# A transformer layer on eight cores: the first feed-forward bias written into PSUM by ScalarE instead of added by matmuls

### What is the reference?

```python
# x: (8, 4096, 1024); one batch element on each core
x = x + layernorm(linear_attention(layernorm(x), W_qkv, W_o))   # 16 heads of 64, chunks of 64
x = x + layernorm(ffn(layernorm(x)))

def qlinear(x, w, b):
    xq, sx = act_quant(x)      # per row: sx = 127 / max|x|, xq = round(x * sx)
    wq, sw = weight_quant(w)   # sw = 1 / mean|w|, wq in {-1, 0, 1}
    return einsum(xq, wq) / (sx * sw) + b

def ffn(x):                    # 1024 -> 4096 -> 1024
    h = layernorm(x) * gamma + beta
    h = gelu(qlinear(h, w1, b1))
    return qlinear(h, w2, b2)
```

### Which lines change?

ScalarE writes bias x `ss1` into each PSUM pair with an activation (Identity, scale `ss1`) before the slab's matmuls, which all accumulate (`start=False`, as before). The matmuls for the bias, the ninth chunk, the split of the bias and the sixteen small copies of it go. The bias is loaded once as a broadcast over the 128 partitions (2 MB) in the place of the K weights, when the last K projection is done; the weights' tile is split in three for that.

```diff
-    O_B1R = O_ONES + 512
-    O_ST = O_B1R + 2048
+    O_ST = O_ONES + 512
...
+    b1b = at("b1b", O_WQKV + 16384, [HID], F32)
...
-    xq1t = [at("xq1t0", O_LT, [1152], BF16), at("xq1t1", O_KSQ, [1152], BF16)]
-    xq1f = [at("xq1f0", O_WQT, [9, 128], BF16), at("xq1f1", O_H1F, [9, 128], BF16)]
+    xq1t = [at("xq1t0", O_LT, [1024], BF16), at("xq1t1", O_KSQ, [1024], BF16)]
+    xq1f = [at("xq1f0", O_WQT, [8, 128], BF16), at("xq1f1", O_H1F, [8, 128], BF16)]
...
             for s in slabs:
                 n = nF(t, s)
-                PE.wait_ge(s_fr[n % 3], before(n))
-                for h in range(2):
-                    b = 2 * s + h
-                    g = b % 4
-                    PE.matmul(half(n, h), lhsT=xf[32 * g:32 * g + 4, 8, :],
-                              rhs=b1r[32 * g:32 * g + 4, (b // 4) * 512:(b // 4) * 512 + 512],
-                              start=True, stop=False, tile_position=(32 * g, 0),
-                              skip_group_check=True)
-            for s in slabs:
-                n = nF(t, s)
+                PE.wait_ge(s_seed, 4 * t + s + 1)
                 for h in range(2):
...
-            srow = xq1t[p][:, 1024:1152].rearrange("p (g r) -> p g r", r=32)
-            V.tensor_copy(out=srow[:, :, 0:4:2], in_=ss1.unsqueeze(-1).broadcast_to([128, 4, 2]))
-            V.drain()
-            V.tensor_tensor(out=srow[:, :, 1:4:2], in0=ss1.unsqueeze(-1).broadcast_to([128, 4, 2]),
-                            in1=srow[:, :, 0:4:2], op=ALU.subtract)
+            V.drain()
             V.tensor_scalar(out=xq1t[p][:, 0:1024], in0=h4[:], scalar1=M32, scalar2=None,
                             op0=ALU.subtract)
             V.drain().then_inc(s_xq1, 1)
...
+        def seed(t, s):
+            n = nF(t, s)
+            if t == 0 and s == 0:
+                A.wait_ge(s_b1, 16)
+            A.wait_ge(s_xq1, t + 1)
+            A.wait_ge(s_fr[n % 3], before(n))
+            A.activation(out=pair(n)[:], in_=b1b[:, s * 1024:(s + 1) * 1024],
+                         func=AF.Identity, scale=c1(ss1, t % 2)).then_inc(s_seed, 1)
...
             if u == T:
                 gelu(0, 2)
+                seed(0, 3)
+                seed(1, 0)
         ln2_sd(T - 1)
         ln3_sd(T - 1)
+        seed(1, 1)
         gelu(0, 3)
+        seed(1, 2)
         for t in range(T + 1):
             if t >= 1:
                 ln5_sd(t - 1)
             if t + 1 < T:
                 gelu(t + 1, 0)
+                seed(t + 1, 3)
             if t >= 1:
                 zn(t - 1)
             if t + 1 < T:
                 for s in range(1, 4):
                     gelu(t + 1, s)
+                    if t + 2 < T:
+                        seed(t + 2, s - 1)
...
-        for g in range(4):
-            for r in range(4):
-                SP.dma_start(out=b1r[32 * g + r:32 * g + r + 1],
-                             in_=(b1hi, b1hi, b1lo, b1lo)[r][32 * g:32 * g + 1]
-                             ).then_inc(s_b1r, 16)
...
+            if k == 2:
+                GP.wait_ge(s_K, 2 * T)
+                GP.dma_start(out=b1b[:], in_=b1_h.partition_broadcast(128)).then_inc(s_b1, 16)
```

More of the change, by code:

```diff
@@ L71, in build @@
     O_ONES = O_MASK + 256
-    O_B1R = O_ONES + 512
-    O_ST = O_B1R + 2048
+    O_ST = O_ONES + 512
     assert O_ST + 2048 <= SB_BYTES
-    wqkv = at("wqkv", O_WQKV, [8, 3072], BF16)
+    wq = at("wq", O_WQKV, [8, 1024], BF16)
+    wk = at("wk", O_WQKV + 16384, [8, 1024], BF16)
+    wv = at("wv", O_WQKV + 32768, [8, 1024], BF16)
     wo = at("wo", O_WO, [8, 1024], BF16)
@@ L103, in build @@
     ones = at("ones", O_ONES, [128], F32)
-    b1r = at("b1r", O_B1R, [1024], BF16)
     st = at("st", O_ST, [512], F32)
     iid = at("iid", O_KSQ, [128], I32)
-    b1w = at("b1w", O_SC, [1024], F32)
-    b1hi = at("b1hi", O_Y, [1024], BF16)
-    b1lo = at("b1lo", O_SBD, [1024], BF16)
     wojk = at("wojk", O_Y, [1024], BF16)
     gsb = at("gsb", O_WQKV, [4096], F32)
-    xq2t = at("xq2t", O_WQKV + 16384, [4096], BF16)
-    xq2f = at("xq2f", O_WQKV + 24576, [2, 32, 128], BF16)
-    zb = at("zb", O_WQKV + 40960, [2, 1024], F32)
+    b1b = at("b1b", O_WQKV + 16384, [HID], F32)
+    xq2f = at("xq2f", O_WQKV + 32768, [2, 32, 128], BF16)
+    xq2t = at("xq2t", O_WO, [4096], BF16)
+    zb = at("zb", O_WO + 8192, [2, 1024], F32)
     gam = at("gam", O_PC, [1024], F32)
@@ L139, in build @@
     wm, wms, th, nth = cols(2), cols(2), cols(2), cols(2)
-    am1, dq1, s1, ss1 = cols(1), cols(2), cols(1), cols(1)
+    am1, dq1, s1, ss1 = cols(1), cols(2), cols(1), cols(2)
     amq, am2, dq2, s2 = cols(4), cols(1), cols(2), cols(1)
@@ L201, in build @@
     s_kc, s_osum, s_oc = sem("wk_centred"), sem("wo_summed"), sem("wo_centred")
-    s_b1 = sem("b1_loaded")
-    s_b1s = sem("b1_split")
-    s_b1r = sem("b1_rows")
+    s_b1, s_seed = sem("b1_loaded"), sem("b1_in_psum")
     s_cst, s_iota, s_S0 = sem("constants"), sem("iota"), sem("state_zero")
@@ L273, in pe_program, with proj @@
     def pe_program(PE):
-        def proj(u, n, c0, sem_done, halves=(0, 1)):
+        def proj(u, n, w, sem_done, halves=(0, 1)):
             hf = h1f[:, u % 2]
@@ L279, in proj @@
                 for kk in range(8):
-                    if u == 0 and c0 == 1024 and h == 0:
+                    if u == 0 and w is wk and h == 0:
                         PE.wait_ge(s_kc, kk + 1)
                     mi = PE.matmul(half(n, h), lhsT=hf[:, kk, :],
-                                   rhs=wqkv[:, kk, c0 + h * 512:c0 + (h + 1) * 512],
+                                   rhs=w[:, kk, h * 512:(h + 1) * 512],
                                    start=(kk == 0), stop=(kk == 7))
@@ L385, in pe_program @@
                 PE.wait_ge(s_h1tp[u % 2], 16 * (u // 2 + 1))
-                proj(u, nK(u), 1024, s_K)
+                proj(u, nK(u), wk, s_K)
             else:
@@ L389, in pe_program @@
                     PE.wait_ge(s_wtp[k], 16 * 2 * NWP // 4)
-                PE.wait_ge(s_b1r, 16 * 16)
                 ffn1(0, [0])
@@ L394, in pe_program @@
                     PE.wait_ge(s_qld, 16)
-                proj(u, nQ(u), 0, s_Q)
+                proj(u, nQ(u), wq, s_Q)
             else:
@@ L405, in pe_program @@
                     PE.wait_ge(s_vld, 16)
-                proj(u, nV(u), 2048, s_V, (0,))
+                proj(u, nV(u), wv, s_V, (0,))
             else:
@@ L413, in pe_program @@
             if u < T:
-                proj(u, nV(u), 2048, s_V, (1,))
+                proj(u, nV(u), wv, s_V, (1,))
             for k in range(2):
@@ L529, in front_a @@
                 V.wait_ge(s_gbl[1], 16)
-            if t < 2:
-                V.memset(xq1t[t][:, 1024:1152], 0.0)
             V.scalar_tensor_tensor(out=h4[:], in0=xs[:, t % 4], scalar=c1(mv3, 2 * t),
@@ L550, in front_b @@
             V.tensor_scalar(out=s1, in0=s1, scalar1=127.0, scalar2=None, op0=ALU.mult)
-            V.reciprocal(out=ss1, in_=c1(dq1, p))
+            V.reciprocal(out=c1(ss1, p), in_=c1(dq1, p))
             V.drain()
@@ L625, in dve_program @@
         V.memset(ones[:], 1.0)
-        V.memset(b1w[:], 0.0)
         V.drain().then_inc(s_cst, 1)
@@ L639, in dve_program @@
             V.drain()
-            V.tensor_tensor(out=wqkv[:, kk, 1024:2048].rearrange("p (h e) -> p h e", e=64),
+            V.tensor_tensor(out=wk[:, kk].rearrange("p (h e) -> p h e", e=64),
                             in0=kst[:, kk].rearrange("p (h e) -> p h e", e=64),
@@ L643, in dve_program @@
                             op=ALU.subtract).then_inc(s_kc, 1)
-        V.wait_ge(s_b1, 16 * 4)
-        V.tensor_copy(out=b1hi[:], in_=b1w[:])
-        V.drain()
-        V.tensor_tensor(out=b1lo[:], in0=b1w[:], in1=b1hi[:], op=ALU.subtract)
-        V.drain().then_inc(s_b1s, 1)
         for i in range(-1, T + 1):
@@ L668, in dve_program @@
                 if t == 0:
-                    V.wait_ge(s_b1r, 16 * 16)
                     V.memset(sbd[:], 0.0).then_inc(s_S0, 1)
@@ L826, in act_program @@
             else:
+                seed(0, 0)
+                seed(0, 1)
                 gelu(0, 0)
@@ L834, in act_program @@
             if t == 0:
-                A.wait_ge(s_b1r, 16 * 16)
                 for kk in range(8):
@@ L844, in act_program @@
                 gelu(0, 1)
+                seed(0, 2)
             now = [p for p in plan[t] if p[0] == "sum"] if t >= 0 else []
@@ L881, in sp_program @@
                          in_=wqkv_h[kk * 128:(kk + 1) * 128, 1024:2048]).then_inc(s_kld[kk], 16)
-        SP.wait_ge(s_cst, 1)
-        for g in range(4):
-            SP.dma_start(out=b1w[32 * g:32 * g + 1].rearrange("p (c n) -> p c n", c=2),
-                         in_=b1_h.rearrange("o (c g n) -> o c g n", c=2, g=4)[:, :, g, :]
-                         ).then_inc(s_b1, 16)
         SP.wait_ge(s_h1, 1)
@@ L891, in sp_program @@
         SP.dma_start_transpose(out=h1f[:, 1], in_=h1t[:]).then_inc(s_h1tp[1], 16)
-        SP.wait_ge(s_b1s, 1)
-        for g in range(4):
-            for r in range(4):
```

(7 more changed lines are left out.)

### What did one profiled run look like?

How to read it: one execution, slowest core, us unless ns; L and a number is a source line. 1 busy time by engine, 2 the same in 40 slices (tenths; PEclk the granted TensorE clock), 3 DMA queues, 4 the chain that set the end, 5 groups by cost and what they waited for, 6 DMA issues and landing times.

```text
span 1659.4 us, 24788 instructions; the slowest of 8 cores (1617.2 to 1659.4 us)
## 1 busy us (share of the span) xinstructions
PE 1463.2 (88%) x8180; PEld 666.0 (40%) x8180; DVE 1100.9 (66%) x1836; ACT 637.7 (38%) x1009; POOL 295.3 (18%) x218
## 2 busy tenths in 40 slices
PE   0566878748999988879999999999999999999997
PEld 0232434324544444333444444444444444444443
DVE  6222536525788877557877777676768777777764
ACT  0445866525755544332323232323223232323231
POOL 1251105333566766200000000000000000000000
PEclk9877989878999999989999999999999999999999
DMA  9778999999999999923342524343343434253332
GB/s 216 178 200 241 251 190 209 192 153 224 237 236 234 240 212 173 190 59 84 76 99 59 116 59 102 72 96 80 80 94 78 97 60 114 58 107 68 89 73 64
DMA packets 351581, 226.61 MB, mean 137 GB/s; under 512 B 314200, under 2 KB 314200, under 8 KB 351456
## 3 DMA queue, kind: packets, MB, share of 16 engines
q1 hardware_dynamic: 329360, 147.95, 46.1%
q0 software_dynamic: 22096, 77.08, 18.1%
HBM read 119.03 MB, written 33.55 MB: 92 GB/s over the span
## 4 chain that ended last, share of the span: by engine, by line
PE 68%; DMA 15%; ACT 4%; SPq 3%; issue 3%; DVE 3%; DVEq 2%; POOL 2%; ACTq 1%; POOLq 0%
PE pz L376 27%; PE pp L364 27%; PE pp L282 10%; DMA h1f<-h1t 6%; DMA xs<-x 3%; DMA x1s<-xs 3%; PE pp L340 2%; PE pp L355 1%; SPq L909 1%; DMA qf<-qt 1%; ACT pc L792 1%; DVEq L443 1%; SPq L937 1%; DMA pc<-w 1%; POOL wo L995 1%
## 5 line engine op out<-in xcount | busy, mean ns | idle before, releaser
L282 PE MATMUL pp<-wqkv,h1f 128*128 128x512 bf16 x1536 | 372.8, 399 | 140.8 <-DMA h1f<-h1t 117.0
L364 PE MATMUL pp<-w1p,xq1f 128*128 128x512 fp8e4 x2048 | 459.3, 383 | 0.0
L376 PE MATMUL pz<-w2p,xq2f 128*128 128x512 fp8e4 x2048 | 447.1, 379 | 0.0
L376 PEld LDWEIGHTS pz<-w2p,xq2f 128*128 128x128 bf16 x2048 | 200.4, 98 | 241.6
L364 PEld LDWEIGHTS pp<-w1p,xq1f 128*128 128x128 bf16 x2048 | 196.4, 99 | 245.8 <-issue 23.0
L282 PEld LDWEIGHTS pp<-wqkv,h1f 128*128 128x128 bf16 x1536 | 150.4, 102 | 332.9 <-issue 179.5
L569 DVE TENSOR_REDUCE st<-gsb 128x1 f32<-128x1024 f32 x128 | 152.5, 1213 | 130.6 <-ACT gsb L800 130.2
L806 ACT ACT_TABLE_LOAD x31 | 39.8, 1283 | 469.5 <-DVE st L608 469.5
L1006 POOL TENSOR_SCALAR lt<-pc,st 128x1024 bf16<-128x1024 f32 x64 | 182.9, 2857 | 191.4 <-DVE wqtp L500 118.9
L800 ACT ACTIVATE gsb<-pp,st 128x1024 f32<-128x1024 f32 x128 | 142.2, 1111 | 106.2 <-PE pp L364 100.3
L340 PE MATMUL pp<-wo,yf 128*128 128x512 bf16 x512 | 118.2, 385 | 14.4 <-ACT yf L777 14.4
(11 more groups left out here) (98 smaller groups left out, 1181.6 us busy)
## 6 DMA issues: line engine op xcount, KB each, us to landing
pc<-w POOLq DMA_DIRECT2D x128, 512.0 KB, 8.9
xs<-x SPq DMA_DIRECT2D x32, 512.0 KB, 5.7
x1s<-xs SPq DMA_DIRECT2D x32, 512.0 KB, 6.4
xs<-x1s SPq DMA_DIRECT2D x32, 512.0 KB, 3.8
out<-xs SPq DMA_DIRECT2D x32, 512.0 KB, 3.0
kst<-w_qkv SPq DMA_DIRECT2D x8, 512.0 KB, 18.4
wqkv<-w_qkv POOLq DMA_DIRECT2D x2, 2048.0 KB, 38.7
wost<-w_o POOLq DMA_DIRECT2D x8, 512.0 KB, 19.2
```

Of the source, the lines that this page charges most:

```text
L282: mi = PE.matmul(half(n, h), lhsT=hf[:, kk, :], rhs=wqkv[:, kk, c0 + h * 512:c0 + (h + 1) * 512], start=(kk == 0), stop=(kk == 7))
L364: mi = PE.matmul(half(n, h), lhsT=xf[:, kk, :], rhs=w1q[:, kk % 4, c0:c0 + 512, kk // 4], start=False, stop=(kk == 7), skip_group_check=True)
L376: mi = PE.matmul(PZ[:, h * 512:(h + 1) * 512], lhsT=xq2f[:, t % 2, kk, :], rhs=w2q[:, kk % 16, h * 512:(h + 1) * 512, kk // 16], start=(kk ...
```

### How long did it take before?

| | |
|---|---|
| time, median of 3 runs (lowest, highest) | 1668.5 us (1668.21, 1668.99) |
| span of the profiled execution (slowest core) | 1659.4 us |
| spans of the 8 cores | 1617.2 to 1659.4 us |
| mean granted TensorE clock of the slowest core | 0.956 |
| PE, DVE, ACT, POOL busy, whole span | 88%, 66%, 38%, 18% |
| from 1200 to 1400 us: PE, DVE, ACT busy | 200.00, 149.09, 59.15 us |
| granted clock from 1200 to 1400 us | 1.00 |
| bias matmuls (L355) | 256, in bursts of 4; 41.6 us idle on weight loads ahead of them |
| first bias matmul, last | 718.8, 1615.2 us |

### What did the forecast say?

The VectorE-ScalarE loop, 27.4 + 1.7 = 29.1 us a tile, was to bound the feed-forward stage above TensorE's 27.8; 18 to 24 us over 30 tiles gave 1668.5 + 20 = 1688 us, 8 times in 10 between 1674 and 1698.

### Faster or slower?

The edit cost 2.0% of the run time.

The changed kernel takes 1.0195 times as long as the kernel before, 95% interval 1.0154 to 1.0236. On the 1668.5 us of before that is 32.5 us (25.7 to 39.4), so 1701 us. The median of the 20 runs of the comparison is 1704.45 us, against 1673.62 us for the 20 runs of before beside them. Some of these 40 runs, the profiled one of the changed kernel among them, were disturbed and are left out of the ratio. The forecast had 1688 us, at most 1698.

The account below looks back on a forecast made before the run.

Parts of the forecast that it names:

- this loop and this order: Feed-forward stage: next tile's seeds 0 and 1, behind the quantised activations, delay Gelu 2 and 3; loop 29.1 us a tile.
- feed-forward term: Feed-forward stage: the longer VectorE-ScalarE loop was claimed to cost 18 to 24 us over 30 tiles.
- TensorE gains about 0.7 us a tile: Feed-forward stage: two bursts of bias matmuls a tile, each 0.33 us, leave TensorE, for a floor of 27.8 us.
- The loop has 1.14 us of slack: Feed-forward stage: VectorE waits for TensorE only 1.14 us a tile, so the VectorE-ScalarE loop needs about 27.4 us.
- The seeds move the last absolute maximum by 1.7 us: Feed-forward stage: seed, Gelu, seed, Gelu at about 1.1 us each end that maximum at 1344.3 instead of 1342.59.
- The small copies of the bias and the broadcast: Before the feed-forward stage: small copies go, a 2 MB broadcast comes in; between 2 us less and 3 us more.
- The clock might fall with TensorE's pauses: Feed-forward stage: TensorE pausing over a microsecond a tile could lower the clock and add time; no size or chance given.

### Why was the prediction right in its mechanism and too small in its size?

The main cause of the measured outcome is the place of the seeds. A seed is ScalarE's write of bias x scale into a PSUM pair, one for each of the four slabs of a tile's first product (`ffn1`). The first and second seed of the next tile stand in ScalarE's program ahead of this tile's third and fourth Gelu, behind a wait for the next tile's quantised activations. That lengthens the loop from VectorE to ScalarE and back to 29.32 us a tile, where TensorE needs 27.63. With those seeds moved behind the last Gelu, and nothing else changed, the period was 27.63 us, TensorE had no pause left in the steady state, and the kernel took 0.9887 (0.9799 to 0.9975) of the time of the kernel before, instead of 1.0195.

The forecast named this loop and this order as the reason for a loss, and had 1688 us, 20 us more than before. What failed is the size of its feed-forward term, 18 to 24 us over 30 tiles. Measured were 24.9 us of longer steady periods, because the shift of the last absolute maximum was taken as 1.7 us and was 2.05, and 5.2 us for which the forecast had no term: pauses of VectorE and the first tile. Term by term:

- **TensorE gains about 0.7 us a tile.** Right, and slightly more: 28.49 to 27.63 us, 0.86, when nothing else holds it. The burst of four bias matmuls took 0.33 us, twice a tile; the rest is lost around the bursts.
- **The loop has 1.14 us of slack, and needs 27.4 us, or 27.1 without the 0.3 us of scale-row work on VectorE.** Right. With the seeds behind the last Gelu, VectorE is behind in the first tiles and does not wait for TensorE, and there the period is 27.10 us: that is the loop by itself.
- **The seeds move the last absolute maximum by 1.7 us, so the loop takes 29.1 us.** The direction was right, the size was not: it moved 2.05 us. The forecast took four times 1.1 us from the end of the quantising, and seed, Gelu, seed, Gelu did take 4.39 us (1327.55 to 1331.94). Left out were two hand-overs, 0.19 us from the end of the quantising to the first seed and 0.10 us from the last Gelu to VectorE. The period became 29.32 us, which the forecast had allowed for longer seeds or hand-overs (29.3) but not taken for its sum; over 30 tiles 0.83 us each is 24.9 us. With one seed less ahead of the fourth Gelu the period was 28.20 us, and with seeds that waited only for the row's scale, 1.6 us earlier, 27.72 us: both where this sum puts them.
- **Left out of the forecast: the first tile, and pauses that slack had hidden.** From the first matmul of the second product (`ffn2`) to the last, thirty steady periods and the last two `ffn2`, which follow each other directly (27.4 us), make 30 x 29.32 + 27.4 = 907.0 us, but 912.4 us were measured, 5.4 us more. The kernel before has 0.2 us more than its sum, so 5.2 us are new. On the profiled core the first two periods, 33.28 and 27.90 us, hold 2.5 us of the excess. The rest, 2.8 us, is nine periods of 29.5 to 29.7 us, each with a single pause of about 0.35 us on VectorE. Such pauses are in the kernel before as well, where a period of 28.85 us is followed by one of 28.14: the wait for TensorE takes them up. In a kernel bound by this loop each is lost. The two other kernels bound by the loop show a like excess: 879.0 us against 30 x 28.20 + 27.4 = 873.4 with one seed less ahead of the fourth Gelu, and 864.5 against 859.0 with the earlier wait. With the seeds behind the last Gelu, where TensorE bounds, it is 857.1 against 856.3.
- **The small copies of the bias and the broadcast: between 2 us less and 3 us more.** The broadcast cost nothing that shows: on the profiled core it had landed at 734.18 us, and the first seed started at 741.09, released by the quantised activations. The last K projection stood 23.9 us ahead of the stage's first matmul before and 23.6 us after. From the first `ffn1` matmul with activations to the first of `ffn2` it became 2.2 us less (46.6 to 44.5 us, mean of the cores). What the small copies at the start of the attention stage were worth was not measured.
- **The clock might fall with TensorE's pauses.** In the steady state it did not: it was 1.00 from 1200 to 1400 us, the 2.4 GHz level, with 188.49 of 200 us busy. Behind the first `ffn2` it fell once on the profiled core, after a pause of 4.07 us: the granted clock was 0.57 from 818 to 822 us, near the 1.2 GHz level, and 1.00 again from 822 to 900, and 16 matmuls took 5.04 us instead of 3.61. That is inside the long first period, and the shorter one behind it gives part of it back.

The first tile in the timeline of the kernel after (start us, us, engine, line, operation); 790.45 to 823.74 is the first period:

```profile
790.45 13.98 PE L363 MATMUL pz<-w2p,xq2f 128*128 128x512 fp8e4 x64
804.27 10.52 PE L351 MATMUL pp<-w1p,xq1f 128*128 128x512 fp8e4 x48
818.86 5.04 PE L351 MATMUL pp<-w1p,xq1f 128*128 128x512 fp8e4 x16 [4.07 <-ACT pp L782]
823.74 13.98 PE L363 MATMUL pz<-w2p,xq2f 128*128 128x512 fp8e4 x64
```

The sum of the stage is 24.9 + 5.2 - 2.2 = 27.9 us, against 28.0 measured (928.9 to 956.9) and 20 forecast. The ratio says 32.5 us, 25.7 to 39.4, which holds 28.0. What remains open is 4.5 us and whether it is real. The other four kernels also took more than their stage explains: by 8 us with the seeds behind the last Gelu (0.9887 is 19 us less than 1668.5, the stage 27 us less), by 10 us with the earlier wait, by 3 us without the bias and by 8 us with one seed less ahead of the fourth Gelu. All five share the rest of the change in the attention stage. The mean span of the eight cores differs less from the stage (with the seeds behind the last Gelu 1611.6 us against 1637.1 for before on the same chip, 25.5 less, where the stage has 27.3 less; 2 to 4 us for all four kernels); it is the slowest core that lags more. In one execution of the kernel before, the first `ffn1` matmul with activations started anywhere from 677.1 to 719.4 us on the eight cores, 697.7 in the mean; in one execution of each of the five kernels derived from it the mean was 718.0 for the change and 698.0 to 707.9 for the rest. All five are later, but no run here could settle an effect of some microseconds against this scatter.

The Trainium skill, page "PSUM — Partial Sum Buffer", section "Engine vs sequencer instructions", states that the queues of ScalarE, VectorE and GpSimd are strict FIFO. The trace agrees: the third Gelu of the tile, whose slab was complete by 1323.04 us, started at 1328.60, only behind the waiting seed. The Trainium skill, page "ScalarE: Activation LUTs", section "What ACT_TABLE_LOAD costs", gives 186 ns, 93 ns for a pointer operand and 0.833 ns for each element; worked out for the seed that is an estimate of 1.13 us, and the trace shows 1.12.

### What carries over to other kernels?

Work moved to an engine with idle time can still cost if it is put ahead of something that another engine waits for, and more so if it brings a wait along: an in-order engine passes the wait on to all that stands behind. Before moving work, measure the slack of the second-longest loop (the wait of its engine for the bounding one; 1.14 us here), add each hand-over, and place the new work behind the last instruction that the loop needs. When a loop without slack becomes the bound, the small pauses that the slack took up come on top (2.8 us here), and so does a first tile in which the loop has not yet settled (2.5 us).

### What did the runs show of the hardware that was not expected?

ScalarE's write into PSUM of 128x1024 elements took 1.12 us both while TensorE worked on another pair (at 1327.55 us in the timeline after the change) and while it paused (at 1347.65). With the seeds moved behind the last Gelu, TensorE was busy for 200.00 of the 200 us from 1200 to 1400 us with four such writes a tile. An Identity activation between two Gelus brought no table load, while each change to the root and back brought two of 1.28 us. The first bias is all zeros in the inputs of the reference, so no run here shows what matmuls with `start=False` make of a seed that is not zero. The pauses of VectorE of 0.35 us look like this in the timeline of the kernel after:

```profile
1310.47 0.69 DVE L571 TENSOR_SCALAR xq2t<-gsb 128x1024 bf16<-128x1024 f32 x1 [0.51 <-issue]
```

The same instruction stood 0.15 us behind its predecessor in other tiles, so 0.36 us was lost here, with nothing in the trace that it waited for. Their cause is open.
